# Opening transfers of a two-layer vision tower in another sequence, with the instruction orders planned anew

## What was changed

On SyncE's queue, the patches by feature of tiles 4-5 and 6-7 stand ahead of the first half of the first attention's weights, and those of tiles 8-9 ahead of the two shifted table copies, where they stood behind. On ScalarE's queue, the patches by token of tiles 4-5 stand ahead of the second half of these weights, and those of tiles 8-9 ahead of the live vectors. A new wait keeps SyncE's planned tasks (buffer zeros, second attention's weights and what follows) until the last patches by token have landed. `XARRIVES` has separate arrivals for the two forms of the patches, two entries of `ARRIVES` change, and all of `GOAL` has new values, so that every engine's order comes out anew.

```diff
-GOAL = {"exp": 461.9, "z": -51.1, "xs": 148.7, "tabs": 161.6, "cs": 128.5, ...
+GOAL = {"exp": 704.4, "z": 19.4, "xs": 29.8, "tabs": 226.3, "cs": -352.0, ...
-ARRIVES = {... ("act", "asum"): 24.5, ... ("pe", "fB"): 35.3,
+ARRIVES = {... ("act", "asum"): 26.2, ... ("pe", "fB"): 35.0,
-XARRIVES = [12.0, 16.4, 21.2, 27.8, 30.5, 37.6]
+XARRIVES = {"tok": [6.5, 11.3, 15.3, 19.3, 23.3, 29.8], "xs": [11.0, 12.0, 16.0, 20.0, 26.0, 30.5]}
             if (e, kind) in (("act", "xs"), ("pe", "tok")) and XGROUPS[x][0] <= n < XGROUPS[x][1]:
-                at = max(at, XARRIVES[x])
+                at = max(at, XARRIVES[kind][x])
@@ SyncE
             by_feature(1)
             by_feature(2)
+            by_feature(3)
+            by_feature(4)
             half_attn0(sp, 0)
-            by_feature(3)
+            by_feature(5)
             sp.wait_ge(tables_ready, 1)
             for half in range(2):
                 at = (PHASES[TILES - 2] + 64 * half) % SEQ
                 sp.dma_start(tables[TILES - 2][64 * half:64 * half + 64, :], added[at:at + 64, :]).then_inc(phased, 16)
-            for j in range(4, len(XGROUPS)):
-                by_feature(j)
             sp.dma_start(maskb[:, :], k["k_mask"]).then_inc(l_mask, 16)
             sp.wait_ge(tokw_ready, PC)
             emptied(sp, uses[("bs", 0, 0)])
             sp.dma_start(OT_[:, 0:3 * KC * DIM], i["in_ffn0"]).then_inc(l_ffn0, 16)
+            sp.wait_ge(l_xt[-1], 16)
 
             for kind, l, n in order("sp"):
@@ ScalarE
             by_token(2)
+            by_token(3)
             half_attn0(act, 1)
-            by_token(3)
             by_token(4)
+            by_token(5)
             act.dma_start(liveB[:, DIM:], i["in_live"][0, DIM:].partition_broadcast(128)).then_inc(l_live, 16)
-            by_token(5)
             act.wait_ge(consts, 1)
```

More of the change, by code:

```diff
@@ L211 @@
 PAIR, TILE, LAYER, EAGER = 6.86, 7.45, 114.2, 1000
-GOAL = {"exp": 461.9, "z": -51.1, "xs": 148.7, "tabs": 161.6, "cs": 128.5, "bs": -12.9, "asum": 199.0, "qs": 24.3, "fB": 247.2,
[4 rows of a table removed]
+GOAL = {"exp": 704.4, "z": 19.4, "xs": 29.8, "tabs": 226.3, "cs": -352.0, "bs": -1092.2, "asum": -407.1, "qs": 55.6, "fB": -55.0,
[4 rows of a table added]
 COST = {"pe": {"tb": 1.6, "cs": 0.5, "bs": 4.3, "qs": 0.3, "fB": 1.75, "fW": 1.75, "bo": 0.9, "tok": 2.6, "lnt": 0.23, "qk": 3.47, "v": 0.88, "s0": 0.68, "s1": 0.58,
@@ L229 @@
 HANDOVER = {"pe": 0.22, "dve": 0.1, "act": 0.1, "pool": 0.1, "sp": 1.5}
-ARRIVES = {("dve", "cw"): 5.3, ("pe", "bs"): 5.3, ("act", "asum"): 24.5, ("pool", "tabs"): 3.6, ("dve", "bs"): 10.0, ("pe", "fB"): 35.3,
+ARRIVES = {("dve", "cw"): 5.3, ("pe", "bs"): 5.3, ("act", "asum"): 26.2, ("pool", "tabs"): 3.6, ("dve", "bs"): 10.0, ("pe", "fB"): 35.0,
            ("pe", "lnt"): 14.0, ("pe", "tb"): 9.6, ("pe", "s"): 34.0, ("dve", "wo"): 39.0, ("sp", "z"): 45.0}
-XARRIVES = [12.0, 16.4, 21.2, 27.8, 30.5, 37.6]
+XARRIVES = {"tok": [6.5, 11.3, 15.3, 19.3, 23.3, 29.8], "xs": [11.0, 12.0, 16.0, 20.0, 26.0, 30.5]}
 EMPTIES = {"cs": "dve", "bs": "dve", "qs": "dve", "fB": "act", "fW": "act", "bo": "dve", "tok": "dve", "lnt": "act", "ot": "act", "proj": "dve",
```

## The program it belongs to

```python
h = tok(x)                                   # LN(768) -> @W + bias -> LN(256) -> + positions; class tokens in front
h = h + attn0(layernorm(h))                  # quant_weight: scale = mean(|w|); clip(round(w / scale), -2, 2) * scale
h = h + tanh(((layernorm(h) @ W1) @ A1) @ A2 + bias)
h = h + attn1(layernorm(h))                  # 16 heads of 16, with biases and a head mask
h = h + experts(layernorm(h))                # score = softmax(x @ Wg + bg); one expert each, cumulative count < 76
```

## Where the time went without the edit

| | before |
|---|---|
| time, median of 3 | 342.17 us (341.18 to 342.19) |
| the profiled execution: span, first to last instruction | 338.5 us (its own device time is not listed apart from the three above) |
| PE busy | 321.4 us (95%) |
| PE weight loads busy | 235.2 us (69%) |
| DVE busy | 193.6 us (57%) |
| ACT busy | 172.0 us (51%) |
| POOL busy | 132.2 us (39%) |
| mean granted TensorE clock | 0.982 |
| moved by DMA | 61.05 MB, mean 180 GB/s |

### Its profile

The page is one execution under the profiler, slowest core; times in us unless marked ns, Lnnn a source line. Parts: engine busy times, 40 slices in busy tenths (PEclk is TensorE's granted clock), DMA queues, the critical chain, the costliest instruction groups (busy, mean ns, idle before and its releaser), DMA issues.

```text
span 338.5 us, 8877 instructions
## 1 busy us (share of the span) xinstructions
PE 321.4 (95%) x3254; PEld 235.2 (69%) x3254; DVE 193.6 (57%) x525; ACT 172.0 (51%) x485; POOL 132.2 (39%) x245
## 2 busy tenths in 40 slices
PE   4988999999999999999999999889999999999993
PEld 3877768888888788887888888785464464464461
DVE  4467999546558957676675998821261351351350
ACT  0869925565457765566766574601450450450440
POOL 1166887624428643654834626530002012012012
PEclk9999999999999999999999999859999999999998
DMA  7999900000000071317001118939999998974300
GB/s 228 411 396 410 424 37 24 25 14 24 25 17 19 18 252 26 137 26 251 23 20 54 50 44 264 386 109 383 380 393 367 351 395 307 353 288 146 113 10 13
DMA packets 38234, 61.05 MB, mean 180 GB/s; under 512 B 10591, under 2 KB 29000, under 8 KB 37840
## 3 DMA queue, kind: packets, MB, share of 16 engines
q1 hardware_dynamic: 33912, 51.14, 42.9%
q10 hardware_dynamic: 2632, 7.10, 5.5%
q0 software_dynamic: 1648, 2.24, 1.9%
HBM read 54.21 MB, written 8.48 MB: 185 GB/s over the span
## 4 chain that ended last, share of the span: by engine, by line
PE 83%; DVE 5%; ACT 4%; POOL 3%; issue 2%; DMA 1%; DVEq 0%; POOLq 0%
PE bank L1106 13%; PE bank L1073 13%; PE bank L959 9%; PE bank L1012 6%; PE bank L1028 5%; PE bank L999 5%; PE bank L989 5%; PE bank L970 5%; PE bank L1084 4%; PE bank L1035 3%; PE bank L1112 3%; PE bank L944 3%; PE bank L1018 2%; PE bank L893 1%; POOL rs L826 1%
## 5 line engine op out<-in xcount | busy, mean ns | idle before, releaser
L860 POOL DMA_INDIRECT out<-mid,idx x12 | 11.7, 978 | 98.5 <-DVE mid L1488 98.5
L841 POOL TENSOR_TENSOR mid<-mid,tab 128x608 f32<-128x608 f32 x32 | 38.5, 1209 | 25.7 <-PE bank L989 14.1
L1106 PE MATMUL bank<-early,mid 128*64 128x256 f32 (+1 forms) x448 | 43.7, 381 | 0.0
L1392 DVE TENSOR_REDUCE mx<-bank 102x16 f32<-102x608 f32 x32 | 25.1, 784 | 30.0 <-PE bank L989 29.8
L1269 ACT ACTIVATE mid<-bank,cols 128x64 f32<-128x64 f32 (+1 forms) x128 | 25.9, 333 | 25.1 <-PE bank L1084 25.1
L1073 PE MATMUL bank<-early,mid 128*64 128x512 f32 (+1 forms) x192 | 36.2, 596 | 0.7 <-ACT mid L1252 0.7
L1106 PEld LDWEIGHTS bank<-early,mid 128*64 128x64 f32 (+1 forms) x448 | 25.3, 123 | 15.8 <-issue 2.9
L959 PE MATMUL bank<-xnT,attn 128*128 128x256 f32 (+1 forms) x160 | 34.9, 371 | 0.7 <-DVE attn L1347 0.7
L959 PEld LDWEIGHTS bank<-xnT,attn 128*128 128x128 f32 x160 | 29.0, 190 | 4.4 <-issue 1.3
L826 POOL TENSOR_TENSOR rs<-rs,mhalf 128x1 f32<-128x1 f32 (+2 forms) x50 | 29.8, 596 | 4.2
L825 POOL TENSOR_SCALAR rs<-mv 128x1 f32<-128x1 f32 (+2 forms) x50 | 12.2, 243 | 40.3 <-DVE mv L1307 38.6
(11 more groups left out here) (154 smaller groups left out, 631.6 us busy)
## 6 DMA issues: line engine op xcount, KB each, us to landing
early<-in_w SPq DMA_DIRECT2D x52, 512.0 KB, 7.8
expert_in<-k_empty SPq DMA_DIRECT2D x6, 514.0 KB, 26.5
early<-in_xf SPq DMA_DIRECT2D x4, 768.0 KB, 16.2
early<-in_xt ACTq DMA_DIRECT2D x4, 768.0 KB, 23.0
xnT<-in_w SPq DMA_DIRECT2D x4, 512.0 KB, 7.9
tokens<-in_w SPq DMA_DIRECT2D x4, 512.0 KB, 8.9
attn<-in_w SPq DMA_DIRECT2D x4, 512.0 KB, 8.8
mid<-expert_in SPq DMA_DIRECT2D x6, 257.0 KB, 6.5
```

Of the source, the lines that this page charges most:

```text
L841: eng.tensor_tensor(km[:, n % 2], bc(kT[:, :, n * PCOLS:(n + 1) * PCOLS], 2, 4), bc(bc(quarterm[:, :], 2, PCOLS), 1, KC), ALU.mult).then_i ...
L1106: ins = mm(Yp[m % 2][a * width:(a + 1) * width, 0:DIM], hT[:, m % 2, c, a * width:(a + 1) * width], w2s[e % W2_SLOTS][:, c, :], start=c == ...
L1392: link(eng.tensor_reduce(mxv, sv, AX.X, ALU.max))
```

## Timing with the edit

Change in run time: +0.91%.

The changed kernel took 344.37 us (median of 4, 343.50 to 344.77), beside 341.68 us (340.90 to 342.19) for the kernel before on the same chip. The ratio is 1.0091, with a 95% interval of 1.0061 to 1.0120: slower by 0.9%, or about 3 us. The profiled execution took 344.77 us with a span of 342.8 us.

A forecast was written before the change was run, and what follows sets the result against it. The prediction took TensorE to bound the kernel, with only idle time to win: 342.2 us less 1.3 us in the opening and 0.2 us from planning anew gave 340.7 us, between 338.0 and 343.3 us.

The forecast's parts named there:

- TensorE bounds the kernel, and the change takes no matmul away: Whole kernel: TensorE is busy in nearly every slice and keeps all its matmuls, so only idle time can be won.
- 3.3 us of idle time that could be won: First 60 us: TensorE's waits of 2.6 us for a normalized tile and 0.7 us for quantized attention weights, at most.
- The third group of patches by token comes little earlier, as nothing is moved from ahead of it: Opening, ScalarE's wait before tile 2's sum: the group lands earlier by an estimated 1 us at most.
- 1.0 of the 2.6 us and 0.3 of the 0.7 us are won: Opening: credit from TensorE's waits for a normalized tile (2.6) and quantized attention weights (0.7), 1.3 us in all.
- The dip behind the routing comes again: From 220 us: clock of 0.50 to 225 us, 0.75 in the next five, expected again whatever the order.
- Planning anew gives 0.2 us more: Between layers: new orders reaching the whole kernel may give a few tenths more, counted as 0.2 us.
- The rival named for the other side: Later attention weights delay quantization and first q/k matmuls; reordered routing stretches slow clock 4 us, costing 2: 344 us; slower 0.17.

## Review

### Why the prediction was wrong

The forecast was 340.7 us (338.0 to 343.3), faster by a little; the kernel took 344.37 us. The main cause of the slowdown is in the new task lists, not in the new order of the loads: with the new loads and the lists of before the kernel took 340.91 us, a ratio of 0.9996 (0.9971 to 1.0021), and with the old loads and the new lists 346.23 us (1.0137). Two things in these lists cost. One is that four pieces of expert weights moved from ahead of the routing to behind it, where they delay the expert inputs by 2 us: putting them back alone brought the changed kernel from 344.37 to 342.68 us. What is left, 0.29% over the kernel before (0.10 to 0.48), goes with the other, a stall of TensorE in the opening with a slow clock behind it. That stall hides what the change could have won: with the expert weights early and, besides, the third group of patches by token sooner, the kernel took 338.70 us, 4.0 us less than with the expert weights early alone.

- "TensorE bounds the kernel, and the change takes no matmul away" held. What did not follow is that only idle time of before could move. The prediction counted 3.3 us of idle time that could be won and looked for no place where new idle time could arise.
- "The third group of patches by token comes little earlier, as nothing is moved from ahead of it" was right in that nothing was won, but the sign was off: expected up to 1 us earlier, it landed at 22.10 us instead of 20.64, so 1.5 us later. This sentence should have been held against the diff. The new plan assumes that ScalarE has these patches at 16.0 us, where the old one had 21.2. The old plan was true to its trace: groups three to six landed at 20.6, 27.6, 30.0 and 37.8 us, for 21.2, 27.8, 30.5 and 37.6 planned. In the changed kernel they landed at 22.1, 25.9, 30.2 and 34.0 us, for 16.0, 20.0, 26.0 and 30.5 planned. A plan that is wrong by up to 6 us about what ScalarE waits for gives lists that stall.
- "1.0 of the 2.6 us and 0.3 of the 0.7 us are won" is the step that failed, with its sign. GpSimd's new list puts tile 2's variance ahead of tile 0's scale and shift, and ScalarE's puts the sums over tiles 2, 3, 4 and 5 ahead of tile 0's normalized rows. That is sound if the patches are there at 16.0 us. At 22.10 us it means that GpSimd is done with tile 0 only at 28.79 us and ScalarE's rows come at 30.59 us instead of 23.40, and TensorE idles 4.4 us in one piece. The old waits are indeed gone, but the new piece is longer: in the first 60 us TensorE idles 9.2 us instead of 8.2. With this one transfer moved to the other queue (and the expert weights early), ScalarE began tile 2 at 19.52 us, the idle piece was 2.1 us, and the kernel took 338.70 us, 0.81% faster than before. The Trainium skill, in "TensorE: Matmul & The Clock Gate", section "Architectural detail: the array is 16× 32×32, not 1× 128×128", says that ScalarE takes its instructions strictly first in, first out; by that rule, the trace agrees, as tile 0's inputs were complete at 28.79 us and the step still came only behind tile 5's sum, at 30.59 us.
- The clock in the opening was not in the sum at all, and it cost more than the 1.0 us of added idle time. Behind the idle piece the granted clock was 0.53 and 0.79 in two stretches of 5 us. With 19 spare matmuls put into that gap it stayed at 1.00 and the routing ended 1.7 us earlier, yet the kernel took 345.75 us: TensorE waited for the expert inputs all the same (1.5 us), and the clock fell there instead, so that the experts' first 16 matmuls took 5.35 us instead of 3.65.
- "The dip behind the routing comes again" held (a clock of 0.65 and 0.67 from 220 to 225 and from 225 to 230 us), and it hides part of what is lost ahead of it. The stretch from the last count of the routing to the experts' first matmul, with the kernel's own warm-up matmuls in it, took 10.30 us before, and 9.26 us with the new loads and old lists, where the slow clock had ended sooner.
- "Planning anew gives 0.2 us more" failed too, with its sign, because only the opening was read. SyncE's list is part of the plan. With 12 instead of 8 pieces of expert weights directly ahead of them, the output stores begin at 215.76 us instead of 209.60, the last scatter takes 4.98 us to land instead of the 2.82 us with the weights early, and TensorE waits 2.11 us for the expert inputs. With the lists of before and only these pieces late the kernel took 346.43 us instead of 340.91. From the start of the last count to the landing of the last scatter it took 5.0 us in all four kernels with eight pieces ahead of the routing and 7.15 to 7.82 us in all four with four, whichever lists they had. The Trainium skill, in "DMA: Bandwidth & Descriptors", section "Queues, rings and completion order", says that each DMA engine goes round the queues that have work for it, a packet at a time. By that rule a scatter that shares the engines with weights and stores gets only its turns; the trace agrees as far as it goes, with 4.98 us at a mean DMA share of 0.39 while the scatter was under way, and 2.82 us at 0.21 with the weights early.
- The rival named for the other side, 344 us by later attention weights and a longer slow clock in the routing, hit the time by another way. A slow clock was part of it, but in the opening. The later attention weights were no cause: the kernel with the new loads and the old lists, in whose opening TensorE shows no wait for them, took 340.91 us.

What stays open: the cost of the late expert weights depends on the rest. By the medians it is 5.5 us with the old lists and 1.7 us with the new ones. In the traces the stretch from the last count to the experts grows by 2.9 us in the one and 2.1 us in the other; 1.0 us of the rest is a slow start of the traced execution that has nothing to do with the weights, and 1.5 us is the clock, which in some kernels fell once more as the experts began and in others did not, after waits of like length (2.12 us with the fall, 2.11 us without). What decides that was not tried.

### What to carry to other kernels

Where fixed instruction lists are made from assumed arrival times, read the assumptions against the trace first: here an input that landed 6 us later than planned held up what stood behind it in its engine's list, and the next engine with it. When the lists of a whole kernel are made anew, compare the transfer queue's list from end to end and not only the stretch that the change is named for; here bulk loads slid behind the routing, ahead of the small transfers that the next stage waits for. Moving a load in the queues and replanning are two changes, and are better timed apart.

### What the runs showed of the hardware

- The two load queues do not share evenly. With about 2.3 MB each up to that point, the third group of patches (tiles 2-3) landed at 13.8 us on SyncE's queue (by feature) and at 20.6 us on ScalarE's (by token) in the kernel before. Moving one 768 KB load from ScalarE's queue to an early place on SyncE's brought its landing from 21.9 to 14.4 us, and ScalarE's start on tile 2 from 21.87 to 19.52 us. The two forms of the patches are other transfers, so the first comparison alone does not show that the queue is the reason.
- The clock fell behind short idle pieces, and not behind all of them. In the kernel with the new loads and the old lists TensorE idled 1.38 and 2.16 us with one pair of transposes between, and the granted clock was 0.87 from 25 to 30 us and 0.79 from 30 to 35 us; in the kernel before it idled 0.21 and 2.16 us at the same place, and the clock stayed at 1.00. In the kernel with the third group sooner it idled once, for 2.09 us, and the clock was 0.69 from 30 to 35 us.
- A fall of the clock at one place can replace one at another: 19 spare matmuls in the opening's idle piece kept it at 1.00 there, and it then was 0.66 from 235 to 240 us, where the changed kernel had 1.00.
